# Output-layer bias of the feed-forward block: moved from POOL to ACT

### Which function is being tuned?

```python
def _qlinear(x, W, b):
    y = q_acc(jnp.einsum('bsk,nk->bsn', q_mul(x), q_mul(W)))   # round to float16
    return q_acc(y + q_mul(b))                                  # add the bias, round again
...
h = jax.nn.relu(_qlinear(x, W1, b1))
y = _qlinear(h, W2, b2)
...
x = x + conv(_ln_c(x)); t = tokens(x); t = t + ffn(_ln_t(t))
```

### What does the change do?

ACT adds the bias itself: after its copy it waits until the copy has been written, waits from the second chunk on until POOL has added the residual of the chunk before (`f_out`, so that `z16` is free), and writes `z16`. POOL keeps the addition of the residual.

```diff
@@ ffn_output on ACT
                 if f >= 1:
                     act.wait_ge(f_z16, nth(i, NQ, f))
                 copy(y16[:, :], ps[0:C, F_VY, :]).then_inc(f_y16, 1)
+                act.wait_ge(f_y16, nth(i, NQ, f + 1))
+                if f >= 1:
+                    act.wait_ge(f_out, nth(i, NQ, f))
+                activation(z16[:, :], y16[:, :], ACT.Identity, bias=bq[0:C, MC:MC + 1]).then_inc(f_z16, 1)
@@ ffn_output on POOL
                 for f in range(NQ):
-                    pool.wait_ge(f_y16, nth(i, NQ, f + 1))
-                    if f >= 1:
-                        pool.wait_ge(f_out, nth(i, NQ, f))
-                    tt(z16[:, :], y16[:, :], bq[0:C, MC:MC + 1].to_broadcast([C, N]), ALU.add)\
-                        .then_inc(f_z16, 1)
                     pool.wait_ge(f_z16, nth(i, NQ, f + 1))
                     pool.wait_ge(f_stored[f % 2], 16 * nth(i, NQ // 2, f // 2 + 1))
                     tt(y_sb[:, f % 2, :], z16[:, :], x_res[0:C, f * N:(f + 1) * N], ALU.add).then_inc(f_out, 1)
```

### What did one profiled run look like?

One profiled execution on the slowest core, in us unless ns is written; L12 is line 12 of the kernel. 1 busy time (PEld: TensorE's weight loads), 2 busy tenths in 40 slices (PEclk: granted clock), 3 DMA queues, 4 the chain that ended last, 5 costly groups with the idle time before them and its releaser, 6 DMA issues.

```text
span 6658.3 us, 237073 instructions
## 1 busy us (share of the span) xinstructions
PE 5808.9 (87%) x93708; PEld 3673.4 (55%) x93708; DVE 5201.5 (78%) x8749; ACT 4032.2 (61%) x6382; POOL 2271.4 (34%) x1995
## 2 busy tenths in 40 slices
PE   5898888888888888888888888888888888888887
PEld 3555555655555555555555565565555555655555
DVE  5787787787778877878778778777787787787877
ACT  3566666666665665666656656666566666565665
POOL 1233243342332333423323334233233342342333
PEclk8999999989999999999999998998999999999998
DMA  4434434434344344343443443434434434344342
GB/s 79 78 73 80 75 73 83 73 76 80 72 81 77 72 80 75 74 84 68 81 76 74 79 76 73 86 68 80 78 73 79 76 71 86 68 80 79 72 79 50
DMA packets 358573, 505.63 MB, mean 76 GB/s; under 512 B 93864, under 2 KB 270585, under 8 KB 351650
## 3 DMA queue, kind: packets, MB, share of 16 engines
q1 hardware_dynamic: 357794, 492.95, 40.8%
HBM read 133.62 MB, written 50.33 MB: 28 GB/s over the span
## 4 chain that ended last, share of the span: by engine, by line
PE 41%; issue 21%; DVE 16%; POOL 10%; ACT 7%; DMA 3%; SPq 1%; DVEq 1%; POOLq 0%; ACTq 0%
PE ps L350 15%; POOL x_lo L1109 5%; PE ps L612 5%; PE ps L530 4%; DVE arena L998 4%; PE ps L562 4%; DVE arena L954 4%; PE ps L632 3%; DVE mx L975 3%; PE ps L556 3%; DMA q_stack<-nm 2%; POOL z L1125 2%; POOL y_sb L1129 2%; DVE r L1058 2%; PE ps L597 2%
## 5 line engine op out<-in xcount | busy, mean ns | idle before, releaser
L975 DVE TENSOR_REDUCE mx<-ps 128x3 f32<-128x432 f32 x2048 | 1159.0, 601 | 330.3 <-PE ps L485 314.5
L1125 POOL TENSOR_TENSOR z<-y,bq 96x512 f16<-96x512 f16 x256 | 287.0, 1121 | 3187.7 <-ACT y L883 3178.7
L1117 POOL TENSOR_TENSOR arena<-arena 128x448 f16<-128x448 f32 (+1 forms) x1024 | 1208.2, 1203 | 357.8 <-ACT arena L832 356.7
L832 ACT ACTIVATE arena<-ps 128x1152 f32<-128x1152 f32 (+1 forms) x1024 | 941.3, 968 | 555.2 <-PE ps L530 546.9
L998 DVE TENSOR_TENSOR arena<-arena 128x704 f16<-128x704 f32 (+1 forms) x1024 | 1127.9, 1142 | 185.0 <-ACT arena L832 181.9
L805 ACT CAST arena<-ps 96x512 f16<-96x512 f32 (+2 forms) x1216 | 725.7, 602 | 899.8 <-PE ps L350 867.0
L954 DVE TENSOR_TENSOR arena<-ps,arena 96x512 f16<-96x512 f32 (+2 forms) x1216 | 782.9, 669 | 404.5 <-ACT arena L805 404.5
L485 PEld LDWEIGHTS ps<-k_stack,q_stack 106*64 106x64 f16 x12288 | 427.6, 113 | 932.9 <-DVE mx L975 619.8
L562 PE MATMUL ps<-v_main,arena 128*64 128x33 f16 x24576 | 670.3, 188 | 112.1 <-issue 111.2
L530 PE MATMUL ps<-q_stack,k_stack 128*128 128x64 f16 x12288 | 561.3, 209 | 229.7 <-DMA q_stack<-nm 104.8
L485 PE MATMUL ps<-k_stack,q_stack 106*64 106x144 f16 x12288 | 703.2, 239 | 59.8 <-DVE mx L975 27.7
(11 more groups left out here) (117 smaller groups left out, 11628.0 us busy)
## 6 DMA issues: line engine op xcount, KB each, us to landing
q_stack<-arena SPq DMA_DIRECT2D x1920, 64.0 KB, 2.3
k_stack<-arena SPq DMA_DIRECT2D x1152, 99.0 KB, 4.2
x_in<-in_x_strips SPq DMA_DIRECT2D x390, 192.0 KB, 2.4
x_res<-in_x_queries SPq DMA_DIRECT2D x64, 768.0 KB, 5.8
y_strips<-y_sb SPq DMA_DIRECT2D x256, 192.0 KB, 2.2
q_stack<-arena SPq DMA_DIRECT2D x768, 48.0 KB
v_left<-v_tmp SPq DMA_DIRECT2D x512, 51.0 KB, 2.0
x_in<-in_x_strips SPq DMA_DIRECT2D x65, 36.0 KB, 1.7
```

Of the source, the lines that this page charges most:

```text
L832: activation(p32[q % NPS][:, cols].rearrange("p (b n) -> p b n", b=len(banks)), ps[:, banks[0]:banks[0] + len(banks), 0:H * 64], ACT.Exp). ...
L975: nc.vector.tensor_reduce(mx[g][:, 0:H * MP[g]].rearrange("p (g b h j) -> p g b h j", b=2, h=3, j=jg) [:, k // jg, half, :, k % jg], ps[:, ...
L1117: tt(p_lo[q % NPS][:, cols], p32[q % NPS][:, cols], hi[:, cols], ALU.subtract)\
```

### How long did it take before?

| what | before |
|---|---|
| time, median of 3 runs (lowest to highest) | 6666.6 us (6665.24 to 6669.03) |
| the profiled execution's own time | 6660.08 us |
| its span | 6658.3 us |
| mean granted TensorE clock | 0.929 |
| PE busy | 5808.9 us (87%) |
| DVE busy | 5201.5 us (78%) |
| ACT busy | 4032.2 us (61%) |
| POOL busy | 2271.4 us (34%) |
| POOL, bias into `z16` (L1125), 256 times | 287.0 us, mean 1121 ns |
| ACT, copy into `y16` (L883), 256 times | 148.8 us, mean 581 ns |

### Faster or slower?

New time over old: 1.0415, so slower.

| what | before | after |
|---|---|---|
| time of four runs, median (lowest to highest) | 6666.99 us (6665.24 to 6669.03) | 6946.27 us (6929.99 to 6952.49) |
| ratio to before, 95% interval | | 1.0415 (1.0395 to 1.0435) |
| span of the profiled execution | 6658.3 us | 6928.2 us |
| mean granted TensorE clock | 0.929 | 0.910 |
| PE busy | 5808.9 us | 5935.4 us |

A forecast was written before the change was run, and what follows sets the result against it. The prediction took the PE, ACT and DVE lockstep from feed-forward network into next layer norm as the bound, delayed by ACT's new wait: about 2.5 us times 63 passes, 158 us, plus 6666.6 gives 6825 us, range 6755 to 6865 us.

The forecast's parts named there:

- Direction and mechanism: Feed-forward into next layer norm: four added ACT operations mostly hidden; ACT waits for POOL's store-delayed addition; slower by over 0.2%, chance 0.90.
- The stall's size: Layer norm's second chunk: DVE's product 3.2 us later in one pass, maxima give back 0.41 us; 2.3 to 2.75 us a pass.
- That leaves 2.75 us in this pass: Delay left before attention starts in the pass read, with nothing else giving back time; taken as about 2.5 us a pass.
- The way to a faster time, put at 6635 us: Lockstep takes up ACT's stall wholly, POOL's shorter work saves 0.5 us a pass, 32 us; faster by over 0.2%, chance 0.05.

### Why was the prediction wrong?

The main cause of the 4.2% is the new wait of ACT for POOL's residual addition of the chunk before. With two slots for the biased output, so that ACT need not wait for it, the changed kernel took 6617.5 us; with that wait alone put into the old kernel, and no work moved, it took 6818.8 us against 6663.8 us. The wait costs because POOL's third addition waits for a store that SyncE issues behind eight other transfers: with the first two stores issued ahead of those, the whole change took 6619.4 us.

The wait alone makes 155 of the 279 us. The rest comes when wait and move meet. ACT's bias, 0.72 us, then stands between the stall and the next layer norm's second chunk. PE's matmul for the variance of that chunk, called the second variance here, comes 2.39 us late, against 1.92 us with the wait alone. And TensorE's clock falls to half behind the stall in 61 of the 63 passes of the loop, and not only in 19: the stretch from the second to the fourth variance takes 1.89 us more than before the change, against 0.52 us.

- **Direction and mechanism: right.** The prediction said that the moved work matters little, and that ACT would stall ahead of the next layer norm until POOL's third addition is done. That addition was to end at the same point of a pass as before, and it ended only 0.19 us later.
- **The stall's size: right in sum, with two parts that offset each other.** The prediction took 2.3 to 2.75 us a pass for what is left of the stall, and the second variance came 2.39 us late, 151 us over 63 passes. It let DVE's first product of the layer norm come 3.2 us late in one pass read, which is 2.7 us for a pass with the mean wait for the store, and had DVE's maxima give back 0.41 us and nothing else. Measured as means over all passes, the product came 3.11 us late, and 0.72 us was given back by the second variance.
- **The step that failed: "That leaves 2.75 us in this pass", with nothing behind it.** The sum ended with the stall and held TensorE's clock as it was. In the changed kernel PE stands idle for 2.99 us on average ahead of the second variance, where it was never idle before. In one pass read it is idle for 2.1 us of a 6 us stretch, and the granted clock falls behind it to a mean of 0.61 for 4.4 us. The stretch from the second to the fourth variance takes 7.61 us in place of 5.72 us. That is 1.89 us a pass and 119 us in all; with the 151 us of lateness it makes 270 us, which is what the two profiled executions differ by. The predicted 6825 us lack this term. It is shown to be the clock and not the restart of the layer norm's lockstep: with PE kept busy by three matmuls without use during the same stall, no pass had half clock there and the stretch took 5.68 us. The last chunk of the layer norm then came 2.23 us later than before the change; times 63 and added to 6667 us this gives an estimate of 6807 us for the stall without the clock, inside the predicted range. The Trainium skill, on the page "TensorE: Matmul & The Clock Gate", section "HAM oscillation — how this bites in real kernels", describes the pattern: a wait in each turn of a loop after which PE works at half clock, paid again in each turn. By that the trace agrees, in 61 of 63 passes.
- **Why the clock fell in nearly every pass: a longer stall, in part by a gain that the prediction didn't see.** DVE's bias and ReLU of the hidden layer got shorter, since POOL's bias no longer ran beside them. These are the lines of that group, before and then after; the two numbers behind the bar are the busy us and the mean ns of one:

```profile
L1058 DVE TENSOR_SCALAR r<-h,bq 128x512 f16<-128x512 f16 x768 | 363.9, 529 | 1.8 <-ACT h L869 1.7
```

```profile
L1062 DVE TENSOR_SCALAR r<-h,bq 128x512 f16<-128x512 f16 x768 | 324.5, 478 | 2.4 <-ACT h L869 2.4
```

  The float8 copy behind it went from 1010 to 960 ns. With the wait alone in the old kernel, where POOL still adds the bias, the TENSOR_SCALAR took 530 ns, and with two slots and the bias on ACT 479 ns: the move shortens it, not the wait. Before the change it takes 345 ns on average where no POOL operation runs beside it (439 of 768) and 774 ns where one does (329). The Trainium skill, page "SBUF — State Buffer", section "Who interferes with whom", says that GpSimd and a VectorE operation in a 2-port performance mode, which a tensor_scalar can enter, exclude each other for the whole instruction. The trace agrees as far as a mean that more than doubles can show it.

  The gain brought ACT's copy of the network's fourth and last chunk (chunk 3), which stands right ahead of the stall, forward by 0.66 us a pass. In the changed kernel it bought nothing, as the stall ends when the store has landed and the third addition is done. It made the stall longer at its start, as ACT's bias behind the stall made it longer for PE at its end: from the first to the second variance it is 5.66 us, against 4.12 us with the wait alone in the old kernel. The traces bear out that the clock goes with PE's idle time. With the wait alone PE was idle for 1.99 us on average in the 19 passes with half clock and for 1.23 us in the 44 without; in the changed kernel it was 3.04 us in 61 passes and 1.48 us in the other two. The single passes overlap, so the length of the gap isn't all that decides, and it was not varied by itself.
- **The way to a faster time, put at 6635 us, was partly real.** The move without the stall is worth 46 us (ratio 0.9936, 0.9919 to 0.9953), but by DVE's shorter operations and not by a lockstep that takes the stall up: ACT's copy of chunk 3, ahead of the layer norm's second chunk, already ends 0.7 us earlier than before the change.

### What carries over to other kernels?

When work moves to another engine its semaphores move too: follow each new wait back to what ends it, through queues that aren't on the path today, since a wait that was free on an idle engine is paid in full on one that a lockstep stands on. Here a second slot for the biased output, or two stores issued earlier, turned a loss of 4.2% into a gain of 0.6%. And where a stall is put into a stage in which PE was busy, the sum needs a term for the clock behind it; here it was nearly as large as the stall.

### What did the runs show of the hardware that was not expected?

- A few more instructions in PE's loop made its branch back to the head slow. With none added the branch took a median of 361 ns in every kernel; with the nine or the three filling matmuls it took 3498 and 3538 ns, and the instruction queue carried 830 packets where it had carried 769, about one more a pass. From the last normalised chunk to the next attention it then took 2.74 and 2.64 us and not 0.49 us, some 140 us over the run. Whether the count of instructions or their place decides this wasn't tried.
- The bias on ACT takes 722 ns for 96x512 float16 out of SBUF, where its copy of the same size out of PSUM takes 581 ns.
